# Tokenizer's last unit: products in the key buffer, reordered adds and coefficient steps, two-piece projection

### Which function is being tuned?

```python
# stage 1, per image: q from the patch mean, k and v from its 16 pixels
reduce_feats = x.mean((3, 5)).reshape(b, c, hw).transpose(0, 2, 1)
kv = _ln(unf, ln_kv_w, ln_kv_b) @ Wkv.T
attn = softmax(einsum('bhpd,bhpnd->bhpn', q * scale, k), axis=-1)
aggre = einsum('bhpn,bhpnd->bhpd', attn, v)
h = reduce_feats + aggre @ proj_w.T + proj_b
# stage 2: recurrence over the 256 tokens
x_new = s * x - dsa * z + fx
z_new = ds * x + s * z + fz
h = layernorm(h + stage2(h))
# stage 3: shared MLP + top 2 of 4 experts, then layernorm
h = layernorm(h + ffn(h))
```

### What was edited?

- The value products of unit 31 go to `prodk`, so they no longer wait for `project(30)` to have read `prodv`; on DVE `tokens(30)` moves from ahead of the four products to between the second and the third.
- On POOL, in unit 30's step, the first addition moves ahead of the shift of unit 31's scores; the second moves from behind the weighing to ahead of it, and the last two stay behind the normalisation. Other steps keep their order.
- On ACT `scale_out` moves from ahead of the exponential of unit 31 to between the third and fourth block of `forcing(0)`.
- On DVE ten of the scan's instructions stand ahead of the products instead of eight, four between the second and third, six behind the fourth; `far_steps` 0 and 1 stand ahead of the products and 2 behind the last scan.
- On PE `project(30)` stands after `values(31, 1)` and `drive(0, 2)`, and `project(31)` is issued as 8 and then 4 pixels; only the second piece waits for POOL's additions.

```diff
@@ -196,6 +196,12 @@
         def image_block(w, i):
 
             return w[C * i:C * i + C, C * i:C * i + C]
+
+        prod_last = prodk[:, :, :, :].rearrange("p c i n -> p (c i n)").rearrange("p (i n t) -> p i n t", i=2, n=N_PIX)
+
+        def products_of(u):
+
+            return prod_last if isinstance(u, int) and u == UNITS - 1 else prodv
 
         x = arena[:, :].rearrange("p (m b c n) -> p m b c n", m=NF, b=2, c=NC)
 
@@ -600,7 +606,7 @@
 
                 c = VALUE_ORDER[k]
                 pool.wait_ge(values_weighted, NC * u + k + 1)
-                part = prodv[:, :, :, G32 * c:G32 * (c + 1)]
+                part = products_of(u)[:, :, :, G32 * c:G32 * (c + 1)]
                 pool.tensor_tensor(part[:, :, N_SUM - N_PRE:N_SUM], part[:, :, N_SUM - N_PRE:N_SUM], part[:, :, N_SUM:N_PIX],
                                    ALU.add).then_inc(pixels_added, 1)
 
@@ -616,14 +622,21 @@
                 if nxt2:
                     patch_sums_first(pool, n + 2, (m + 2) % NF)
                     patch_sums_rest(pool, n + 2)
-                if nxt:
+                if nxt and not nxt2:
+                    add_pixels(n, 0)
                     shift_scores(n + 1)
-                add_pixels(n, 0)
-                if nxt:
+                    add_pixels(n, 1)
                     weigh_scores(n + 1)
-                add_pixels(n, 1)
-                if nxt:
                     norm_scores(n + 1)
+                elif nxt:
+                    shift_scores(n + 1)
+                    add_pixels(n, 0)
+                    weigh_scores(n + 1)
+                    add_pixels(n, 1)
+                    norm_scores(n + 1)
+                else:
+                    add_pixels(n, 0)
+                    add_pixels(n, 1)
                 add_pixels(n, 2)
                 add_pixels(n, 3)
 
@@ -737,10 +750,10 @@
                     for j in range(L):
                         act.activation(dst[:, j], out_mat, ACT.Copy, scale=cz[:, j + 1, o:o + 1]).then_inc(scaled_out, 1)
 
-            def forcing(h):
+            def forcing(h, blocks):
 
                 act.wait_ge(coefs, N_COEFS)
-                for b in range(N_BLOCK):
+                for b in blocks:
                     act.wait_ge(drive_mm, N_BLOCK * h + b + 1)
                     for i in range(2):
                         act.activation(block_of(z[h], b, i), by_step(drive_bank(h, b, i)), ACT.Identity,
@@ -750,14 +763,14 @@
                 nxt = not isinstance(n, int) or n + 1 < UNITS
                 nxt2 = not isinstance(n, int) or n + 2 < UNITS
                 if not nxt:
-                    forcing(0)
+                    forcing(0, range(N_BLOCK - 1))
+                    scale_out()
+                    forcing(0, range(N_BLOCK - 1, N_BLOCK))
                 if nxt2:
                     squares(n + 2, (m + 2) % NF, 0)
                     squares(n + 2, (m + 2) % NF, 1)
                 if nxt:
                     pixel_rstd(n + 1)
-                if nxt and not nxt2:
-                    scale_out()
                 if nxt2:
                     take_means(n + 2, (m + 2) % NF)
                 if nxt:
@@ -771,7 +784,7 @@
             pipeline(act, step, UNITS)
 
 
-            forcing(1)
+            forcing(1, range(N_BLOCK))
 
             def norm_sq(i):
                 act.wait_ge(centred_mm, i + 1)
@@ -989,7 +1002,7 @@
                         for half in range(2):
                             rows_of = slice(C * half, C * half + C)
                             mm = pe.matmul(qp[C * i:C * i + C, half, 3 * PT:4 * PT], image_block(projw, half),
-                                           prodv[rows_of, i, n, :], start=(n == 0), stop=(n == N_SUM - 1))
+                                           products_of(u)[rows_of, i, n, :], start=(n == 0), stop=(n == N_SUM - 1))
                 if hi == N_SUM:
                     mm.then_inc(projected_mm, 1)
 
@@ -1055,13 +1068,14 @@
             def last_step(n, m):
                 drive(0, 1)
                 values(n, m, 0)
-                project(n - 1, 0, N_SUM)
                 values(n, m, 1)
                 drive(0, 2)
+                project(n - 1, 0, N_SUM)
                 values(n, m, 2)
                 values(n, m, 3)
                 drive(0, 3)
-                project(n, 0, N_SUM)
+                project(n, 0, N_SUM - N_PRE)
+                project(n, N_SUM - N_PRE, N_SUM)
 
             for n in range(UNITS - 1):
                 step(n, n % NF)
@@ -1376,8 +1390,11 @@
                 dve.wait_ge(values_mm, NC * u + k + 1)
                 dve.wait_ge(weights_spread[c], 32 * (u + 1))
                 if k == 0:
-                    dve.wait_ge(projected_mm, u)
-                dve.tensor_tensor(prodv[:, :, :, G32 * c:G32 * (c + 1)], by_pixel(ring[k % 2][:, :, :]),
+                    if isinstance(u, int) and u == UNITS - 1:
+                        dve.wait_ge(scores_mm, UNITS)
+                    else:
+                        dve.wait_ge(projected_mm, u)
+                dve.tensor_tensor(products_of(u)[:, :, :, G32 * c:G32 * (c + 1)], by_pixel(ring[k % 2][:, :, :]),
                                   by_pixel(wbc[:, c]), ALU.mult).then_inc(values_weighted, 1)
 
             def tokens(u, m):
@@ -1456,7 +1473,7 @@
                     dve.scalar_tensor_tensor(chunks(dst[o], d + 1, NCK), chunks(src[1], own, NCK - 1 - d + own), coef[o][:, 1:2],
                                              chunks(jump_tmp[o], d + 1, NCK), ALU.mult, ALU.add).then_inc(carry_step[h], 1)
 
-            EARLY, BEFORE_TOKENS = 5, 9
+            EARLY, BETWEEN, BEFORE_TOKENS = 6, 8, 11
 
             query_var(0)
             query_scaled(0)
@@ -1499,16 +1516,20 @@
                 for j in range(1, EARLY):
                     scan_ahead(0, j)
                     scan_on(0, j)
-                tokens(n - 1, (m - 1) % NF)
+                far_steps(0)
+                far_steps(1)
                 value_products(n, m, 0)
                 value_products(n, m, 1)
-                for level in range(3):
-                    far_steps(level)
+                for j in range(EARLY, BETWEEN):
+                    scan_ahead(0, j)
+                    scan_on(0, j)
+                tokens(n - 1, (m - 1) % NF)
                 value_products(n, m, 2)
                 value_products(n, m, 3)
-                for j in range(EARLY, BEFORE_TOKENS):
+                for j in range(BETWEEN, BEFORE_TOKENS):
                     scan_ahead(0, j)
                     scan_on(0, j)
+                far_steps(2)
 
             pipeline(dve, lambda n, m: last_step(n, m) if isinstance(n, int) and n == UNITS - 1 else step(n, m), UNITS)
             tokens(UNITS - 1, (UNITS - 1) % NF)
```

### What did one profiled run look like?

How to read it: one execution, slowest core, us unless ns; L and a number is a source line. 1 busy time by engine, 2 the same in 40 slices (tenths; PEclk the granted TensorE clock), 3 DMA queues, 4 the chain that set the end, 5 groups by cost and what they waited for, 6 DMA issues and landing times.

```text
span 879.2 us, 23479 instructions
## 1 busy us (share of the span) xinstructions
PE 838.2 (95%) x9144; PEld 360.6 (41%) x9144; DVE 717.9 (82%) x1189; ACT 483.5 (55%) x782; POOL 524.4 (60%) x387
## 2 busy tenths in 40 slices
PE   5799999999999999999999997898999999999996
PEld 2134334344344343343343443464444444444442
DVE  5788888888888888888888888894788788788785
ACT  3646456455454464564554554358666566566562
POOL 2699999999999999999999964101121121121110
PEclk9999999999999999999999998999999999999999
DMA  9588998989989989999899764000000000000000
GB/s 374 158 240 252 260 283 245 263 267 260 275 250 260 286 242 259 278 250 263 256 253 264 217 168 111 2 2 2 0 13 13 25 13 13 25 13 13 25 13 36
DMA packets 70560, 141.60 MB, mean 161 GB/s; under 512 B 5440, under 2 KB 5440, under 8 KB 69440
## 3 DMA queue, kind: packets, MB, share of 16 engines
q1 hardware_dynamic: 70464, 140.21, 55.4%
HBM read 68.88 MB, written 4.19 MB: 83 GB/s over the span
## 4 chain that ended last, share of the span: by engine, by line
PE 39%; POOL 37%; issue 7%; DVE 7%; ACT 4%; DMA 3%; SPq 2%; POOLq 1%; DVEq 0%; ACTq 0%
POOL sb_rows L497 11%; POOL sb_prodv L604 7%; POOL sb_rows L502 6%; PE ring L1207 5%; POOL sb_wgt L592 4%; PE ring L1177 4%; POOL sb_rows L504 3%; POOL sb_score L586 3%; PE ring L952 3%; PE bank_ms L1219 3%; DMA sb_wbc<-sb_wgt 3%; SPq L545 2%; PE bank_ms L924 2%; PE qp L991 2%; PE qp L1162 2%
## 5 line engine op out<-in xcount | busy, mean ns | idle before, releaser
L952 PE MATMUL ring<-sb_arena,sb_wqkv 64*64 64x512 f32 x2048 | 254.1, 599 | 2.3 <-DVE sb_prodk L1349 1.5
L1380 DVE TENSOR_TENSOR sb_prodv<-ring,sb_wbc 128x1024 f32<-128x1024 f32 x128 | 151.8, 1206 | 43.6 <-DMA sb_wbc<-sb_wgt 25.4
L1349 DVE TENSOR_TENSOR sb_prodk<-ring,sb_qbuf 128x1024 f32<-128x1024 f32 x128 | 150.6, 1218 | 22.3 <-PE ring L952 16.8
L648 POOL TENSOR_TENSOR sb_parts_q<-sb_arena,sb_const 128x512 fp32r<-128x512 f32 x15 | 15.6, 1039 | 245.6 <-DVE sb_arena L1585 194.4
L497 POOL TENSOR_TENSOR sb_rows<-sb_arena 128x2048 f32<-128x2048 f32 x31 | 142.2, 4586 | 15.8 <-DVE sb_sum L489 15.8
L692 ACT ACTIVATE sb_xsq<-sb_arena 128x2048 f32<-128x2048 f32 x64 | 118.6, 1901 | 2.0 <-DMA sb_arena<-x 2.0
L952 PEld LDWEIGHTS ring<-sb_arena,sb_wqkv 64*64 64x64 f32 x2048 | 66.3, 132 | 115.6 <-issue 72.3
L991 PEld LDWEIGHTS qp<-sb_prodv,sb_tok_w 64*64 64x64 f32 x3072 | 93.1, 137 | 40.4 <-issue 40.2
L991 PE MATMUL qp<-sb_prodv,sb_tok_w 64*64 64x128 f32 x3072 | 98.8, 276 | 5.2 <-POOL sb_prodv L604 5.2
L604 POOL TENSOR_TENSOR sb_prodv<-sb_prodv 128x256 f32<-128x256 f32 x128 | 92.8, 735 | 10.7 <-DVE sb_prodv L1380 10.7
L663 ACT ACTIVATE sb_means<-sb_sum 128x256 f32<-128x256 f32 x32 | 13.3, 416 | 146.9 <-POOL sb_sum L507 143.1
(11 more groups left out here) (248 smaller groups left out, 1450.1 us busy)
## 6 DMA issues: line engine op xcount, KB each, us to landing
sb_arena<-x SPq DMA_DIRECT2D x64, 1024.0 KB, 7.4
sb_wbc<-sb_wgt SPq DMA_DIRECT2D x256, 256.0 KB, 5.7
out<-sb_arena SPq DMA_DIRECT2D x16, 256.0 KB, 2.0
sb_rest_w<-rest_w SPq DMA_DIRECT2D x1, 950.5 KB, 21.3
sb_const<-const SPq DMA_DIRECT2D x1, 264.5 KB, 3.0
sb_tok_w<-tok_w SPq DMA_DIRECT2D x1, 260.5 KB, 2.9
sb_const<-const SPq DMA_DIRECT2D x1, 256.0 KB, 21.6
```

The costliest lines, as they stand in the source:

```text
L952: mm = pe.matmul(ring[slot][C * half:C * half + C, i, :], image_block(w, i), x[C * i:C * i + C, m, half, c], start=True, stop=True)
L1349: dve.tensor_tensor(by_pixel(prodk[:, c]), by_pixel(ring[c % 2][:, :, :]), q[:, :, None, :].to_broadcast([P, 2, N_PIX, G32]), ALU.mult).th ...
L1380: dve.tensor_tensor(prodv[:, :, :, G32 * c:G32 * (c + 1)], by_pixel(ring[k % 2][:, :, :]), by_pixel(wbc[:, c]), ALU.mult).then_inc(values_ ...
```

### How long did it take before?

| what | value |
|---|---|
| time, median of 3 | 879.07 us (879.02 to 881.27) |
| profiled execution: its own time, its span | 881.01 us, 879.2 us |
| busy share of the span | PE 95%, DVE 82%, POOL 60%, ACT 55% |
| granted PE clock, 519 to 528 us | 1.00 |
| granted PE clock, 537 to 543 us, and 551 to 556 us | 0.62, 0.66 |
| ACT `scale_out`, 32 instructions from 523.88 us | 7.74 us |
| POOL last `norm_scores`, start and length | 534.12 us, 1.28 us |
| DVE `far_steps`, all three levels | 545.04 to 547.60 us |
| PE after `tokens(31)` | without a gap from 556.44 us to the wait of 1.96 us before 590.38 us |

### Faster or slower?

Change in run time: -0.39%.

| | kernel before | changed kernel |
|---|---|---|
| median of 15 runs (range) | 880.06 us (879.02 to 883.43) | 876.87 us (874.38 to 881.54) |
| ratio, 95% interval | | 0.9961 [0.9948, 0.9974] |
| profiled execution: time, span | 881.01, 879.2 us | 876.87, 875.1 us |
| DVE, start of `tokens(31)` | 555.64 | 552.51 |
| DVE, difference behind the last scan step of half 0 (`scan_last(0)`) | 562.70 | 557.51 |

The changed kernel is faster by 0.39%, 3.4 us. The two profiled executions differ by 4.1 us of span. The lead is 5.2 us where `from_before(1)` starts, still 5.2 us at the first `logits`, and 4.1 us at the second; from there to the end both take 261.3 us. Of the 5.2 us, 0.15 were there before the last unit, since this execution came to its score maximum that much earlier. So two things have to be explained: how the 5.2 us were won, and where 1.1 of them went in this execution.

The account below looks back on a forecast made before the run. DVE was taken to set the end from stage 1's last unit to from_before(1). Tokens(31) 2.65 us earlier plus 1.84 us for two scan pairs gave 4.5 us at carry(0) and carry(1); forecast 874.7 us, range 873.2 to 876.8.

Parts of the forecast that it names:

- the joint: At carry(0), and the same at carry(1): the terms were claimed to sum to 4.5 us earlier.
- With scale_out moved, VectorE gains 1.03 us at the score sum: Unit 31's score sum on DVE: the exponential comes early enough on ACT, so the first wait, 1.03 us, goes.
- With the products in the key buffer, the wait of 2.63 us for the projection of unit 30 goes: DVE at tokens(30): it stands later, when project(30) should be done, so the second wait, 2.63 us, goes.
- the weights only as a risk: Ahead of the products: weight DMAs end close before they start, which may eat some of the gain.
- Three scan pairs more and one coefficient level less ahead of the last product, which ends at 548.3 us: DVE before the last product's end: 549.95 - 3.66 + 2.0; pairs cost 0.92 us each, the level some 0.75.
- The last projection takes 4.5 us as before, so the tokens come at 553.0 us: PE's project(31): starts at once, lowered clock kept; tokens(31) starts at 553.0 instead of 555.64 us, 2.65 us earlier.
- Two scan pairs fewer behind the tokens, 1.84 us: DVE behind tokens(31): two scan pairs fewer are left before carry(0), a gain of 1.84 us.
- TensorE can follow by at most 2.65 + 1.96 us: PE from tokens(31) through local(1), then its 1.96 us wait: its own chain can give at most 4.6 us.
- Nothing behind 590 us changes: Everything after PE's from_before(1) at 590.38 us: claimed to stay unchanged.

### Why was the prediction right in direction and size, and which steps of it were not?

The main cause of the measured outcome: VectorE sets the end of the passage from stage 1 to stage 2, and the change took 5.04 us out of it between the score maximum of the last unit and the end of the first scan (34.97 to 29.93 us), because its waits of 1.03, 2.63 and 1.69 us were removed or filled with work and one of 0.71 us came. Counted over that stretch, VectorE's idle time fell from 6.09 to 1.43 us and its busy time from 28.88 to 28.50 us. TensorE followed: `from_before(1)`, its first work that needs the result of `carry(1)`, starts 0.23 us behind VectorE both before and after. In the profiled executions TensorE's clock then gave 1.1 us back: they differ by 4.1 us. The medians differ by 3.2 us (3.4 by the ratio, interval 2.3 to 4.6). The forecast was 874.7 us in a range of 873.2 to 876.8, against 879.07 then; 876.87 were measured beside 880.06 for the kernel before; carried over by the ratio, 879.07 becomes 875.6, inside the range, while 876.87 itself stands 0.07 us outside. So 4.4 us were forecast and 3.4 came, a shortfall that lies within the interval. That the joint came out near the forecast (5.04 us, forecast 4.5) is luck in part: one reason for it was wrong, and a missed wait and an oversized term nearly cancelled, as follows.

Point by point:

- "With scale_out moved, VectorE gains 1.03 us at the score sum": right. The sum starts 3.37 instead of 4.44 us behind the score maximum, and putting the 32 small ScalarE instructions (7.74 us) back alone costs 1.09 us at the end of the scan.
- "With the products in the key buffer, the wait of 2.63 us for the projection of unit 30 goes": the wait went, but the buffer was not the reason. With the products put back into their old buffer VectorE didn't wait for the projection either, and reached the end of the scan 0.96 us sooner. The projection had become quick enough to be done: it started 1.6 us earlier and took 2.85 us, not 4.94, and ended 1.9 us before VectorE was free. What ends VectorE's wait there now is a weight DMA, which lands at 541.0 us, 6.0 us after its issue; the prediction had named the weights only as a risk.
- "Three scan pairs more and one coefficient level less ahead of the last product, which ends at 548.3 us": it ended at 548.40, in part by luck. Counted from the score maximum it came 1.40 us earlier than before, where 1.66 were forecast. The sum lacks the new wait of 0.71 us, and the work that moved ahead of the product added about 1.55 us, not 2.0.
- "The last projection takes 4.5 us as before, so the tokens come at 553.0 us": the term was mis-sized. It took 2.85 us at full speed and ended at 551.3; VectorE was still busy with its own scan pairs and the last coefficient level and came to the tokens at 552.51. Counted from the score maximum that is 2.98 us earlier than before, not 2.65, and makes up 0.33 of the 0.54 us by which the gain at the end of the scan was larger than forecast.
- "Two scan pairs fewer behind the tokens, 1.84 us": from the tokens to the scan's end it was 7.06 us and is 5.00, so 2.06. The order of VectorE's work put back alone costs 1.98 us at the end of the scan.
- "TensorE can follow by at most 2.65 + 1.96 us": the mechanism was right and turned out to matter more than the prediction made of it. The wait of 1.96 us was all used, so TensorE has no slack left there. Half speed in its work behind the tokens was seen in four variants of the changed kernel (products in the old buffer, VectorE's old order, and the two with idle-time matmuls in stage 3), and in all but the second `from_before(1)` started 1.6 us later than VectorE would allow.
- "Nothing behind 590 us changes": the order of the work didn't change, but the time did, by 1.1 us in the two profiled executions. At the second of two waits of TensorE at the start of stage 3 (0.90 and 2.20 us) the clock fell to half for a stretch, and the stretch was longer in the changed kernel's trace: from the first to the second logits 16.12 us against 15.02 before, and 13.37 where the clock stayed up. With three idle-time matmuls in those waits the stretch was gone, and the median fell from 876.87 to 873.80 us. That the change itself makes the stretch longer isn't shown: the changed kernel with the ScalarE block put back had none in its trace (13.37 us), and the kernel before with only that block moved had a longer one (16.33 us). The matmuls weren't tried on the kernel before either.

The Trainium skill, in "TensorE: Matmul & The Clock Gate", section "What's actually happening", says that the array's clock is gated to 1.2 or 2.4 GHz by how busy TensorE has been, and that the point at which it changes varies because what the chip watches doesn't restart with the kernel. This case's traces agree as to the two levels: the granted clock is 1.00 or 0.50 wherever a stretch is short enough to hold one level. They also show that the point varies, but not why: a wait of 2.45 us ahead of the same matmuls was followed by half speed in the kernel before and one of 2.50 us by full speed in the changed kernel with the ScalarE block put back.

What stays open: of the 5.04 us, moving the ScalarE block explains 1.09 and VectorE's order 1.98, each undone alone; nearly all of both is idle time of VectorE that came back (1.00 and 1.93 us). The remaining 2 us or so, 1.7 of them idle time too, go with GpSimd's order, TensorE's order, the two-piece projection and the two projections' full speed, which were not taken apart; an undone part and a different clock can't be told apart in one trace. That the two-piece projection is worth little while it runs at full speed is argued from the trace (it ended 1.2 us before VectorE asked for it), not shown. It may be what keeps it there: in the two traces with one piece TensorE waited 3.94 us ahead of the projection, which then took 4.52 and 4.41 us; in the six with two pieces it waited 0.56 to 2.97 us, and the projection took 2.85 us each time. None of the parts put back moved the median clear of the spread of its runs.

### What carries over to other kernels?

When one engine sets the end of a passage, sum its waits there and ask for each what the next source to end it would be: here a projection's wait turned into one for weight DMAs, and moving independent small work of VectorE ahead of it was worth 2.0 us at the end of the scan. A gain worked out at a joint isn't yet a gain at the end: check whether TensorE has short waits behind the joint and whether its own slack is used up by the change, since the clock can take back nearly as much as a reordering brings (1.7 to 3.0 us in one stretch here, against 3.4). Where TensorE waits for a chain of short instructions on other engines, matmuls that nobody reads are worth a try, cut to fit the wait; here six stretched the passage by 1.7 us and left the median where it was (876.67 us), three brought 3.1 us.

### What did the runs show of the hardware?

- The same stretch of stage 3 took 13.37 us in three traces (the two with idle-time matmuls ahead of it, and one without that stayed at full speed) and 15.02 to 16.33 in the five others, all without them; the work in it is the same, and the granted clock fell to 0.50 in those five alone.
- These two waits alone don't decide whether half speed comes: the changed kernel with the ScalarE block put back had the same waits of 0.90 and 2.20 us as the changed kernel and stayed at 1.00. The executions of these two kernels spread over about 7 us (874.38 to 881.54, and 873.98 to 880.66), with mean granted clocks from 0.984 to 0.994; those of the kernel before over 4.4 us in the 15 beside the changed kernel (879.02 to 883.43) and over 5.8 us in all (878.92 to 884.68).
- A weight transfer of 256 KB took 4.3 to 4.4 us from issue to landing in three traces and 6.0 us in five. It was the same transfer of the last unit each time. In the changed kernel it took 6.0 us and VectorE waited 0.71 us for it; with the products back in the old buffer it took 4.3 us and VectorE didn't wait. Why it takes one time or the other stays open.
- A float32 matmul of 128x512 is recorded as two instructions; with four of them in a row they took 0.9 us each at full speed (3.60 us in all).
